# Attention scores: one 128-row matmul per head against zero-padded queries, in place of a row-tiled pair

## The diff under test

Queries are kept in four tiles `qz[p % 2][h]`, each of 128 partitions, in which the rows of the other head are zero. The scores of head h are one matmul of `kT` in full (128 rows) against `qz[..][h]`. The eviction of a query tile becomes two instructions, one for each half of the partitions. GpSimd zeroes the four tiles at the start, after the second load of x, with the other loads of x behind that, and all engines that waited for its memsets wait for the four new ones too. The DMA scratch is set to 8192 bytes.

```diff
-    nc = bass.Bass("TRN2", target_bir_lowering=False)
+    nc = bass.Bass("TRN2", target_bir_lowering=False, dynamic_dma_scratch_size=8192)
...
+    rZ = m.take(8192)
...
-    qT = at("qT", [128, 2 * TOK], BF16, rQ)
+    qz = [[at(f"qz{a}{h}", [128, TOK], BF16, o + 4096 * h) for h in range(2)] for a, o in enumerate((rQ, rZ))]
...
-            for tg in range(1, NTG):
-                x_load(tg)
-            wkq_load(1)
+            x_load(1)
... (the memsets of before)
+            for a in range(2):
+                for h in range(2):
+                    e.memset(qz[a][h][:, :], 0.0).then_inc(sem["one_pool"], 1)
+            for tg in range(2, NTG):
+                x_load(tg)
+            wkq_load(1)
...
-            e.wait_ge(sem["one_pool"], 4)
+            e.wait_ge(sem["one_pool"], 8)
...
-                q0 = (p % 2) * TOK + qb * 512
                 for h in range(2):
-                    i = e.matmul(psS[g % 2][:, h * 512 + noff(g):(h + 1) * 512], kT[64 * h:64 * h + 64, k0:k0 + 128],
-                                 qT[64 * h:64 * h + 64, q0 + noff(g):q0 + 512], start=True, stop=True,
-                                 tile_position=(64 * h, 0))
+                    i = e.matmul(psS[g % 2][:, h * 512 + noff(g):(h + 1) * 512], kT[:, k0:k0 + 128],
+                                 qz[p % 2][h][:, qb * 512 + noff(g):(qb + 1) * 512], start=True, stop=True)
...
                 elif kind == "Q":
-                    o = (a % 2) * TOK + b * 512
-                    i = e.tensor_scalar(qT[:, o:o + 512], bank[:, :], qkvb[:, a:a + 1], None, ALU.add)
+                    for h in range(2):
+                        r = slice(64 * h, 64 * h + 64)
+                        i = e.tensor_scalar(qz[a % 2][h][r, b * 512:(b + 1) * 512], bank[r, :], qkvb[r, a:a + 1], None,
+                                            ALU.add)
+                        if h == 0:
+                            mine(i)
```

## What the kernel has to compute

```python
# B, S, E, H, D = 4, 4096, 1024, 16, 64; hidden 4096
qkv = einsum('bse,ehd->bshd', x, qkv_w) + qkv_b
q, k, v = split(qkv, 3, axis=-1)
logits = einsum('bqhd,bkhd->bhqk', q, k) / sqrt(D)
probs = softmax(where(causal, logits, large_negative), axis=-1)
attn = einsum('bhqk,bkhd->bqhd', probs, v)
x = layernorm(x + einsum('bqhd,hde->bqe', attn, out_w) + out_b)
# feed-forward: layernorm, 8-bit rounding of x, ternary weights, 1024 -> 4096,
# gelu, layernorm, the same again 4096 -> 1024
x = layernorm(x + ffn(x))
```

## Baseline

| | |
|---|---|
| time, median of 3 runs | 1467.89 us (1466.11 to 1468.95) |
| span of the profiled execution, core 5 | 1460.8 us |
| its busy time: TensorE, VectorE, ScalarE, GpSimd | 1263.2, 874.2, 781.0, 277.3 us |
| score matmuls, L534 | x1280, 229.3 us busy, mean 354 ns |
| first and last score matmul start | 43.0 and 856.8 us |
| value matmuls, L555 | x4352, 242.3 us busy |
| projections of K and Q, L482 | x768, 239.0 us busy, mean 392 ns |
| exponentials, L673 | x640, 546.0 us busy, mean 875 ns |
| TensorE idle before L517, for `wo` | 23.6 us |

### Its profile

The page is one execution under the profiler, slowest core; times in us unless marked ns, Lnnn a source line. Parts: engine busy times, 40 slices in busy tenths (PEclk is TensorE's granted clock), DMA queues, the critical chain, the costliest instruction groups (busy, mean ns, idle before and its releaser), DMA issues.

```text
span 1460.8 us, 30104 instructions; the slowest of 8 cores (1453.8 to 1460.8 us)
## 1 busy us (share of the span) xinstructions
PE 1263.2 (86%) x9988; PEld 637.7 (44%) x9988; DVE 874.2 (60%) x1253; ACT 781.0 (53%) x1058; POOL 277.3 (19%) x383
## 2 busy tenths in 40 slices
PE   4899999999999989989558955589999999999896
PEld 1444555555454545545324422244444444444442
DVE  1332267566664646647225445688878888888874
ACT  0245778777786768869525620444444444444441
POOL 3111121312114121221213322101111111121111
PEclk9999999999999989989679976899999999999998
DMA  9911047657353443525841153000000000000000
GB/s 148 162 40 30 3 136 236 185 182 231 109 151 101 125 126 109 182 70 167 226 146 59 59 136 66 1 1 29 16 15 15 15 16 15 16 16 29 15 15 29
DMA packets 45934, 125.25 MB, mean 86 GB/s; under 512 B 4704, under 2 KB 21088, under 8 KB 44128
## 3 DMA queue, kind: packets, MB, share of 16 engines
q1 hardware_dynamic: 34272, 101.84, 22.2%
q0 software_dynamic: 11376, 19.40, 8.9%
q10 hardware_dynamic: 144, 2.10, 0.4%
HBM read 125.94 MB, written 16.78 MB: 98 GB/s over the span
## 4 chain that ended last, share of the span: by engine, by line
PE 56%; DVE 14%; issue 9%; ACT 9%; DMA 7%; POOL 4%; DVEq 0%; ACTq 0%; POOLq 0%; SPq 0%
PE psA L632 12%; PE pf L482 10%; PE pf L492 8%; PE psS L534 8%; ACT ptb L673 8%; PE psS L615 7%; PE psA L555 6%; DMA xr<-xq 3%; DVE hp L909 3%; DMA wo_s<-wo 2%; PE pf L517 2%; POOL st L398 1%; DVE q L954 1%; DMA wv_s<-wv 1%; PE pf L597 1%
## 5 line engine op out<-in xcount | busy, mean ns | idle before, releaser
L673 ACT ACTIVATE ptb<-psS 128x1024 bf16<-128x1024 f32 (+7 forms) x640 | 546.0, 875 | 266.7 <-PE psS L534 251.5
L555 PEld LDWEIGHTS psA<-vv,ptb 128*128 128x128 bf16 x4352 | 215.1, 99 | 175.6 <-issue 67.5
L632 PE MATMUL psA<-w2s,q2T 128*128 128x512 fp8e4 x1024 | 251.9, 391 | 25.4 <-ACT q2T L685 25.4
L555 PE MATMUL psA<-vv,ptb 128*128 128x65 bf16 x4352 | 242.3, 195 | 34.4 <-DVE ptb L852 17.8
L482 PE MATMUL pf<-xT,wkq_s 128*128 128x512 bf16 x768 | 239.0, 392 | 32.1 <-DMA xT<-xt 16.6
L534 PE MATMUL psS<-qT,kT 64*128 64x512 bf16 (+7 forms) x1280 | 229.3, 354 | 13.6 <-ACT ptb L673 10.2
L372 POOL TENSOR_TENSOR ptb<-ptb,dmaskb 128x128 bf16<-128x128 bf16 x224 | 128.0, 575 | 560.0 <-ACT ptb L673 557.2
L615 PE MATMUL psS<-w1s,q1T 128*128 128x512 fp8e4 x1024 | 230.3, 384 | 2.9 <-ACT q1T L685 2.9
L700 ACT ACTIVATE gt<-hp 128x1024 bf16<-128x1024 f32 x64 | 67.6, 1057 | 165.8 <-DVE hp L909 165.7
L615 PEld LDWEIGHTS psS<-w1s,q1T 128*128 128x128 bf16 x1024 | 100.5, 99 | 123.4 <-issue 9.0
L632 PEld LDWEIGHTS psA<-w2s,q2T 128*128 128x128 bf16 x1024 | 97.6, 100 | 127.9 <-issue 37.9
(11 more groups left out here) (84 smaller groups left out, 994.8 us busy)
## 6 DMA issues: line engine op xcount, KB each, us to landing
stage<-w1t SPq DMA_DIRECT2D x64, 512.0 KB, 4.7
stage<-w2t SPq DMA_DIRECT2D x64, 512.0 KB, 4.8
xT<-xt POOLq DMA_DIRECT2D x8, 1024.0 KB, 39.7
wspill<-tern SPq DMA_DIRECT2D x64, 128.0 KB, 1.8
xr<-xq SPq DMA_DIRECT2D x16, 512.0 KB, 3.9
out<-xr SPq DMA_DIRECT2D x16, 512.0 KB, 2.7
wkq_s<-wkq POOLq DMA_DIRECT2D x8, 512.0 KB, 5.6
w1s<-wspill SPq DMA_DIRECT2D x4, 1024.0 KB, 12.2
```

The lines of the kernel that those rows point to most:

```text
L555: i = e.matmul(psA[:, h * 512 + c * 65:h * 512 + (c + 1) * 65], ptb[:, po:po + 128], vv[:, vo + 65 * h:vo + 65 * (h + 1)], start=(kb == 0 ...
L632: r = e.matmul(psA[:, nn * 512:(nn + 1) * 512], q2T[:, cc * 128:(cc + 1) * 128], w2s[:, cc * E + nn * 512:cc * E + (nn + 1) * 512], start= ...
L673: e.activation(bass.AP(ptb, (g % 3) * 1024 + noff(g), [[3 * 1024, 128], [512, 2], [1, w]]), bass.AP(psS[g % 2], noff(g), [[1024, 128], [51 ...
```

## Expected

TensorE was taken to set the pace through most of attention, ScalarE's exponentials close behind. Pairs' terms (+23, +8, about 5 each for pairs 0 and 7) summed to +41 us, less some 2 us for clock: 1507 us, between 1487 and 1523 us.

## Measured

The kernel now needs 0.64% more time.

The changed kernel takes 1476.99 us (1476.58 to 1477.54) against 1467.74 us of the kernel before on the same chip: a ratio of 1.0064, 95% interval 1.0049 to 1.0079. It is slower by 9.3 us (0.6%), far less than the 39 us that were forecast, and within the 2% that the prediction's chances call the same. Spans of the profiled executions grow from 1460.8 to 1475.1 us on their slowest cores (5 before, 7 after). Some runs, whatever the kernel, find several cores slower at a lower granted clock; the ratios here leave them out.

The account below looks back on a forecast made before the run.

Parts of the forecast that it names:

- the prediction's chances: Whole kernel: faster 0.05, same 0.03, slower 0.92.
- the split evictions land on an idle VectorE: Query evictions, now split, were said to fall on VectorE while it is idle; no time was added for them.
- pair 0: First pair of heads, partly bound by DMA: about 5 us added.
- pairs 1 to 4: Pairs running two projection matmuls a step: about 6 us a pair, +23 us in all.
- pairs 5 and 6: Steps with one projection matmul, ScalarE nearly full: only some 0.06 us added to a 0.93 us period, +8 us for both.
- pair 7: Last pair of heads, with more filler: about 5 us added.
- the second stream of the scores: Full-width attention steps: two full streams of 0.43 to 0.44 us replace the 0.33 us pair, its gap gone: +0.11 us a step.
- its strongest way to the other side: Late pairs' clock stays high, up to 25 us back, and the values lose the 0.11 us gap too: 1460 us; faster 0.05.
- the "little" of the prediction: Attention steps narrower than 256 columns: a little time back, with nothing changed at 256 columns.
- a TensorE with fewer holes: Where the clock fell to 0.74, TensorE may lose less clock: some 2 us back.
- the memsets: Zeroing the four query buffers at the start falls in the wait for the first x; no time was added.
- The wait for `wo`: The 23.6 us wait is triggered by a projection and moves along, so it hides next to nothing.

## Review

### Why the prediction was wrong

**The main cause of the measured loss is the second instruction that evicts each query tile, a cost that the prediction waved away.** It said that the split evictions land on an idle VectorE. VectorE is indeed idle for 40% of the span, but the eviction is on TensorE's path: 11 times TensorE waits for it on core 0, to score with the new queries or to reuse their PSUM bank, and an instruction of 64 partitions lasts 0.75 us, just like one of 128. The waits on it grew from 5.4 to 14.9 us on core 0 (from 6.6 to 14.9 us in the mean of the eight cores). With nothing but this eviction changed in the kernel before, it took 1481.47 us, 1.0104 of its time; with this eviction alone taken back from the changed kernel it took 1462.13 us, 0.9971. So the step is shown from both sides, at 0.9 to 1.0%, 13 to 15 us.

Where the time went, in us against the kernel before, by pairs of heads (each from the start of one pair's first exponential to that of the next; one profiled execution each, mean of the eight cores):

| | predicted | the change | eviction alone in two | all but the eviction |
|---|---|---|---|---|
| ahead of pair 0 | 0 | +0.8 | +0.5 | -0.1 |
| pair 0 | +5 | +2.2 | +4.6 | -2.3 |
| pairs 1 to 4 | +23 | -0.3 | +6.7 | -4.2 |
| pairs 5 and 6 | +8 | +9.3 | +4.4 | +4.6 |
| pair 7 | +5 | +0.2 | -0.7 | -0.9 |
| behind its last exponential | 0 | +1.1 | +1.9 | +0.2 |

**The step that failed in the sum was the second stream of the scores.** The prediction gave a step of full width 0.11 us more, for two streams of 512 columns in place of a row-tiled pair side by side, less a gap of 0.11 us behind the pair that would go. Pairs 1 to 4 were to lose 23 us by it; they took 355.2 us before, 354.9 us in the changed kernel, and 351.0 us with the eviction whole, at a granted clock of 1.00 each time. Two gaps went, not one: the values ahead of the scores also shrank, from 0.34 to 0.24 us, and the step went only from 1.10 to 1.11 us. With the second head's score left out, a step stayed at 1.10 us in the row-tiled form and fell from 1.11 to 0.92 us in the form of 128 rows. A row-tiled matmul of 512 columns thus cost, with its two gaps, what two plain ones cost. The gap ahead could be read from the trace of the kernel before: eight value matmuls lasting 0.41 us took 0.34 us to the next start, while the same eight take 0.24 us now. The prediction did name it, but only in its strongest way to the other side, which together with a higher clock in the late pairs came to 1460 us; with the eviction whole the kernel took 1462.13 us. The Trainium skill, "TensorEngine Tiling (Array Packing)", section "Tiling Modes", states that changing the tiling mode drains TensorE. By that rule a mode used between two others pays twice in each step, and the traces agree, with about 0.1 us on each side. In these gaps the next weight load, of 0.09 to 0.10 us, does not start either; no run tells how much of the 0.1 us is that load and how much is waiting.

**On narrow steps the same gaps make the new form cheaper,** more than the "little" of the prediction: the 32 diagonal steps of pair 1 fell from 31.68 to 30.09 us (core 0) in the changed kernel. Its full steps grew from 56.03 to 57.80 us, but most of that is the eviction: with it whole they take 56.21 us, and the diagonal ones 30.36 us. So in that kernel, of 1462.13 us, pairs 1 to 4 are each 0.8 to 1.2 us shorter than before on core 0, and pair 0 by 3.0 us, both parts taken together.

**Pairs 5 and 6: the size came out by luck, with the wrong limit.** The prediction added 8 us, by 0.06 us to a step of one projection matmul, since TensorE's work would reach just above ScalarE's. The two pairs took 9.3 us more, but about half of that is the eviction (4.4 us with it alone in two). The step grew by 0.09 us, from 0.92 to 1.01 us, though TensorE's own work in it is only 0.89 us (0.43 us of scores, 0.22 us of projection, 0.24 us of values). What binds is a loop over two steps through one PSUM buffer: an exponential of 1.02 us, a semaphore, the scores up to their last result, a semaphore. Two steps take 2.02 us, so some 0.2 us is left for each semaphore, an estimate from these figures. The scores' part grew from 0.39 to 0.60 us, and half of 0.21 us is 0.105 us a step. With exponentials of 768 columns in place of 1024 in these pairs (0.81 us, TensorE's work unchanged) the step was back at 0.90 to 0.91 us, and the kernel at 1468.95 us. With the row-tiled form in these two pairs alone it was at 0.92 us, and the kernel took 1469.45 us; the exponentials lasted 1.02 us there, so ScalarE alone does not set the 1.01 us. In the kernel of 1462.13 us these pairs are still 2.2 to 2.3 us each longer than before (3.0 to 3.7 us on core 0): that is what the loop costs, 32 steps of 0.09 us a pair less what narrow steps give back, and why the new scores gain only 0.3%.

**The clock: 2 us were hoped for from a TensorE with fewer holes, and no run shows what the clock gave.** The mean granted clock of the eight cores was 0.947 before, 0.951 in the changed kernel and 0.956 with the eviction whole. It rose most in pair 7, from 0.81 to 0.86 and 0.88, yet pair 7 took 149.9, 150.1 and 149.0 us: what it gave back there is not told apart from the second stream, for which the prediction had added 5 us. The longer waits worked the other way. With the eviction alone in two instructions the mean was 0.943, and four stretches of core 0 that had shown a granted clock of 1.00 showed 0.79 to 0.86. A stretch of 8 us at 0.79 holds 3.4 us at the lower level of 1.2 GHz (2 x 0.21 x 8), which loses up to 1.7 us of TensorE's work. Core 0 started its last scores 15.2 us later there (852.82 to 867.98 us), of which its waits for queries explain 10.3 us (5.4 to 15.7 us) and its waits for keys 1.8 us; that the rest, some 3 us, was lost at four such stretches is an estimate and was not measured by itself. The Trainium skill, "TensorE: Matmul & The Clock Gate", "Part 1: The HAM clock gate", says that the clock is gated by how busy the engine has been recently; the trace agrees, with a wait of 1.66 us ahead of the drop from 1.00 to 0.79, where a wait of 0.88 us had left it at 1.00.

**What held:** the memsets, the later loads and the smaller DMA scratch cost nothing that is seen (with the scores row-tiled again 1.0094 of before, with the eviction alone 1.0104). The wait for `wo` nearly kept its length: 24.4 us before and 26.7 us after in the mean of the eight cores. The feed-forward part, from the last scores to the end, took 604.0 and 603.9 us. The side, slower, came out right, but only by 0.6%, which the prediction's chances count as the same and gave 0.03, and for a reason that it had ruled out: the part on which it built its 41 us is a gain of 0.3%.

### What to carry to other kernels

A row-tiled matmul among plain ones has to be priced from the start of what runs ahead of it to the start of what runs behind it: here it pays a gap of 0.1 us on each side, so a pair of 512 columns is worth no more than two plain matmuls, and a narrower pair is worth less. Splitting an eviction across partitions doubled its time (two of 0.75 us in place of one), and that counts wherever another engine waits for its end, however idle its engine looks on average. Where a buffer goes back and forth between two engines, add up the full length of what each does to it and of the semaphores between: with two buffers, half of that sum is the least a step can take, even when both engines have time to spare.

### What the runs showed of the hardware

- An eviction of 64 partitions x 512 from PSUM takes 0.75 us, the same as one of 128 x 512 (medians of 64 and of 32 instructions on core 0).
- One row-tiled 64-row matmul of 512 columns, alone in its step, holds TensorE for 0.32 us to the next start, just as the pair does; a plain one holds it for 0.22 us.
- TensorE's busy time in the scores rose by 108 us (229.3 to 337.1 us), and with the eviction whole the kernel became 0.3% faster. The gaps around row-tiled matmuls stand in no row of TensorE as a wait. The one behind them shows in the row of the weight loads that follow, as idle time of "issue": ahead of those of the projections of K and Q it was 106.0 us before and 51.9 us after (slowest cores).
